# Attention scores in two 64-row tiles of TensorE's array instead of one 128-row tile

## Chip, cores, metric

One core of one Trainium2 chip. The metric is device microseconds of one execution of the whole kernel, median of three runs.

## What is computed

A pre-layernorm transformer layer: attention, then a mixture of experts. x is 8 x 512 x 128 (B, T, C), 16 heads of 8 channels, 8 experts with 512 hidden units, top 2.

```python
x = x + attn(layernorm(x), W_qkv, b_qkv, W_proj, b_proj)
x = x + ffn(layernorm(x), Wg, alpha, ln_w, ln_b, fc1_w, fc1_b, fc2_w, fc2_b)

# attn
logits = jnp.einsum('bthc,bshc->bhts', q, k) * scale      # scale = 8 ** -0.5
logits = jnp.where(causal[None, None], logits, -jnp.inf)
attn = jax.nn.softmax(logits, axis=-1)
output = jnp.einsum('bhts,bshc->bthc', attn, v)

# ffn, for each expert e
hdn = _layernorm(xf, ln_w[e], ln_b[e])
a = jax.nn.gelu(hdn @ fc1_w[e] + fc1_b[e], approximate=True)
out = out + (a @ fc2_w[e] + fc2_b[e]) * comb[:, e:e + 1]  # comb: top-2 gates times alpha
```

## The kernel before

Everything is float32 in effect. The scores are computed with bf16 matmuls: q and k are each split into three bf16 parts (`PARTS`), and six products of parts (`STACKED`) times 8 channels are stacked along the contraction, so that one matmul gives a head's scores. These are the "stacks": `stack_q` and `stack_k`, two buffers each (batch b uses b % 2), 128 partitions x 16 heads x 512 positions. Product p of channel d lies in row p + 9 d (`ROW_STEP`), the rows between are zeros. The last three rows (`MAX_ROW` = 125) hold minus one in `stack_k` and the three parts of the row's largest score in `stack_q`. SyncE's queue writes the stacks from `parts` with small DMAs (`stack_up`), six products for each of q and k and each half of the heads. At the start of the program the first ones are issued by ScalarE's queue (`BY_SCALAR`), after DVE and GpSimd have cleared the stacks (`init_stacks`, `init_second`).

The work is cut into G = 32 groups of 4 heads (`HPG`), four to a batch. A group passes twice over its scores:

- pass 1 (`pass1`, six pieces `LARGEST` to a group): queries lie along the partitions. For each of the four query blocks, with w = 512, 384, 256 or 128 keys, a matmul of the identity with `causal` (L661) puts the mask of the diagonal block into the PSUM bank, then one matmul to a head (L665, 125 rows) adds the scores, and DVE takes the largest of each row (L953). `scores` has four banks, two to a piece, used in turn: piece m waits until DVE is done with piece m - 2 (`s_max`).
- `max_parts` (POOL), `maxT` (PE L703, a bf16 transpose whose output is 48 columns wide), a copy on DVE (L959) and one DMA (`store_max`, L526) bring the largest scores into the last three rows of `stack_q`.
- pass 2 (`pass2`, units `UNIT`, 11 to a group): keys along the partitions. One matmul to a head (L682, 128 rows) gives score minus largest, ScalarE takes the exponential into `probs` (L829), POOL cuts the causal triangle out of the diagonal blocks (L1268). A unit of 4 or 3 blocks has one head, of 2 blocks two heads, of 1 block four.
- `pv` (L696): float32 matmuls of `v1` with `probs`, the four heads in four 32-column tiles of the array (`tile_position=(0, 32 * h)`), each in two instructions. Four to a group, one for each key block.

pass 2 and all other small matmuls share a ring of three PSUM banks (`banks`, `RING`): unit n waits until the exponential of the unit three places before it in the ring is done.

The order is written out by a table of ticks: one tick to a unit of pass 2, 11 to a group. Pass 1 of the pieces of group g stands at ticks 0, 2, 4, 6, 8, 10 (`SCORE_AT`), pass 2 of its unit u 24 ticks behind (`LAG`), its `pv` 7 ticks (`PV_LAG`) behind the last unit of a key block. Within a tick: pass 1, pass 2, `pv`, then what `extra` holds for this tick (layernorm, projections, splits and stacks of the next batch, output projection, gate and ranking of the batch done, `maxT`). Every engine walks this one list in order (`walk`). Once attention is through, 39 tiles of tokens go through the experts (L749 to L776, TensorE-bound, with a gap where the last batches' lists are awaited).

```python
            def pass2(n):
                g, u, w, heads = unit_of(n)
                b, hg = divmod(g, NG)
                wait_bank(pe, ("pass2", n))
```

TensorE's instructions take the tile of the array that the operands' partitions and the output's columns need: with 125 or 128 rows and 128 columns the whole array, `pv` 128 x 32 tiles, `maxT` a 128 x 64 tile.

## Time and profile before

| | |
|---|---|
| median of 3 runs | 569.75 us (568.06 to 572.97) |
| the profiled execution: its time, its span | 571.06 us, 568.9 us |
| its mean granted TensorE clock | 0.954 of full speed |
| TensorE matmuls busy (PE) | 488.9 us, 86% of the span |
| VectorE busy (DVE) | 362.7 us, 64% |
| ScalarE busy (ACT) | 323.3 us, 57% |
| GpSimd busy (POOL) | 342.2 us, 60% |

The span is the time from the first to the last instruction. PEld are TensorE's weight loads. A matmul's recorded duration holds the way through the array as well as its columns, so that matmuls that follow each other overlap in the records: how fast they stream is read from their starts, or from the chain of waits. "L682" is line 682 of the kernel.

### The profile page before, as it was taken

The numbers are of one execution on the slowest core, as the hardware profiler recorded it, in microseconds if no ns is written. First come the engines' busy times: TensorE is split into PE (matmuls) and PEld (weight loads), VectorE is DVE, ScalarE is ACT, GpSimd is POOL, SyncE is SP. The second block draws the span as 40 slices with busy tenths as digits, with TensorE's granted clock in tenths as the row PEclk, the third lists the DMA queues.
The fourth block names the chain that finished last, engine by engine and source line by source line (L and its number), as shares of the span: only waits on it lengthen the run. The fifth ranks groups of instructions, "written<-read, shape, count | busy, mean of one in ns | idle before, by whom it ended". The sixth has DMA issues, their size and how long they took to land.

```text
span 568.9 us, 11517 instructions
## 1 busy us (share of the span) xinstructions
PE 488.9 (86%) x3520; PEld 295.6 (52%) x3552; DVE 362.7 (64%) x900; ACT 323.3 (57%) x661; POOL 342.2 (60%) x550
## 2 busy tenths in 40 slices
PE   3489999999999999999899998787992999999930
PEld 1245444454444444444445453255881888888830
DVE  4577868789789789778889877732544522222216
ACT  2137776776666666676676676652550545555510
POOL 5854564477866867867767856745556454544420
PEclk9979999999999999999999999978996899999885
DMA  2313133134224224224214203166842776666339
GB/s 61 97 52 100 64 85 115 53 88 126 77 80 132 79 78 133 75 81 135 73 59 119 84 25 94 47 209 210 270 160 81 231 247 202 190 208 193 114 121 330
DMA packets 52722, 70.81 MB, mean 124 GB/s; under 512 B 11063, under 2 KB 38430, under 8 KB 52662
## 3 DMA queue, kind: packets, MB, share of 16 engines
q1 hardware_dynamic: 47478, 59.19, 34.3%
q0 software_dynamic: 4320, 8.53, 4.4%
q10 hardware_dynamic: 864, 2.36, 1.1%
q8 instruction: 29, 0.48, 0.3%
q14 instruction: 31, 0.25, 0.1%
HBM read 36.49 MB, written 20.94 MB: 101 GB/s over the span
## 4 chain that ended last, share of the span: by engine, by line
PE 62%; DVE 16%; issue 6%; DMA 5%; another core or an unknown queue 3%; POOL 3%; ACT 2%; SPq 2%; ACTq 0%; POOLq 0%; DVEq 0%
PE scores L759 11%; PE acc_bank L768 11%; PE acc_bank L696 9%; PE scores L665 8%; PE banks L682 8%; DVE row_max L953 6%; PE scores L661 4%; PE banks L632 3%; DVE z L911 3%; DMA y_in<-y_dram 2%; SPq L511 1%; PE banks L723 1%; PE banks L619 1%; PE banks L711 1%
## 5 line engine op out<-in xcount | busy, mean ns | idle before, releaser
L829 ACT ACTIVATE probs<-banks 128x512 f32<-128x512 f32 (+1 forms) x352 | 186.4, 559 | 86.3 <-PE banks L682 76.8
L953 DVE TENSOR_REDUCE row_max<-scores 128x2 f32<-128x1024 f32 (+2 forms) x192 | 196.5, 1040 | 53.7 <-PE scores L665 50.4
L1268 POOL TENSOR_SCALAR_AFFINE_SELECT probs<-probs 128x256 f32<-128x256 f32 (+1 forms) x192 | 92.4, 489 | 61.6 <-ACT probs L829 58.7
L682 PE MATMUL banks<-stack_q,stack_k 128*128 128x512 bf16 (+1 forms) x509 | 115.9, 300 | 2.2 <-ACT probs L829 1.0
L1298 POOL DMA_INDIRECT y_dram<-y,z_in x71 | 69.7, 982 | 74.6 <-DVE y L1137 61.3
L859 ACT ACTIVATE hidden<-scores,w_in 128x256 f32<-128x256 f32 (+1 forms) x156 | 63.2, 455 | 83.6 <-PE scores L759 29.9
L665 PE MATMUL scores<-stack_k,stack_q 125*128 125x256 bf16 (+3 forms) x512 | 103.7, 304 | 1.5
L696 PE MATMUL acc_bank<-probs,v 128*32 128x512 f32 (+3 forms) x1024 | 97.2, 454 | 0.2
L1243 POOL DMA_INDIRECT z_dram<-z,pos x64 | 64.0, 1001 | 32.5 <-DVE pos L1045 17.5
L768 PE MATMUL acc_bank<-hidden,w_in 128*128 128x256 f32 (+1 forms) x312 | 74.2, 380 | 7.2 <-issue 6.5
L759 PE MATMUL scores<-hdnT,w_in 128*128 128x256 f32 (+1 forms) x312 | 69.7, 367 | 1.4 <-ACT hdnT L852 0.7
L661 PEld LDWEIGHTS scores<-causal,ident_b 128*128 128x128 bf16 x352 | 24.7, 98 | 86.3 <-DVE row_max L953 55.1
L682 PEld LDWEIGHTS banks<-stack_q,stack_k 128*128 128x128 bf16 x512 | 45.3, 98 | 39.7 <-ACT probs L829 11.2
L768 PEld LDWEIGHTS acc_bank<-hidden,w_in 128*128 128x128 f32 x312 | 55.5, 200 | 15.5 <-issue 8.0
L759 PEld LDWEIGHTS scores<-hdnT,w_in 128*128 128x128 f32 x312 | 56.7, 196 | 9.1 <-issue 1.9
L661 PE MATMUL scores<-causal,ident_b 128*128 128x128 bf16 (+2 forms) x323 | 50.6, 238 | 11.7 <-DVE row_max L953 6.4
L1131 DVE TENSOR_SCALAR yT<-acc_bank,w_in 128x256 f32<-128x256 f32 (+1 forms) x39 | 17.8, 457 | 50.7 <-PE acc_bank L768 36.9
L1137 DVE TENSOR_TENSOR y<-banks,z_in 128x256 f32<-128x256 f32 (+1 forms) x39 | 15.6, 400 | 53.2 <-issue 30.5
L665 PEld LDWEIGHTS scores<-stack_k,stack_q 125*128 125x128 bf16 x512 | 42.8, 99 | 7.2 <-issue 0.3
L696 PEld LDWEIGHTS acc_bank<-probs,v 128*32 128x32 f32 x1024 | 20.7, 109 | 28.2 <-issue 20.7
L776 PE MATMUL banks<-ident,yT 128*128 128x128 f32 x71 | 14.8, 283 | 9.6 <-issue 8.8
L852 ACT ACTIVATE hdnT<-banks,w_in 128x256 f32<-128x256 f32 (+1 forms) x39 | 21.2, 543 | 1.8 <-PE banks L749 1.7
(161 smaller groups left out, 497.4 us busy)
## 6 DMA issues: line engine op xcount, KB each, us to landing
w_in<-in_wpack SPq DMA_DIRECT2D x39, 516.0 KB
o_dram<-oT SPq DMA_DIRECT2D x32, 256.0 KB
stack_k<-parts SPq DMA_DIRECT2D x95, 64.0 KB
stack_q<-parts SPq DMA_DIRECT2D x93, 64.0 KB
z_in<-z_dram SPq DMA_DIRECT2D x32, 132.0 KB
xt<-in_x SPq DMA_DIRECT2D x8, 256.0 KB, 3.8
onT<-o_dram SPq DMA_DIRECT2D x8, 256.0 KB
o_inv<-inv_dram SPq DMA_DIRECT2D x8, 256.0 KB
```

The source lines that it names most:

```text
L661: pe.matmul(cols[:, :, w - P:w], ident_b[:, :], causal[:, 0:per_bank, :], start=True, stop=False, skip_group_check=True)
L665: mm = pe.matmul(used[i // per_bank][:, i % per_bank, :], q[0:K1, hh, blk * P:blk * P + P], k[0:K1, hh, 0:w], start=False, stop=True, skip ...
L682: mm = pe.matmul(cols[:, i, :], k[0:K2, hh, blk * P:blk * P + P], q[0:K2, hh, blk * P:T], start=True, stop=True)
L696: mm = pe.matmul(acc_bank[32 * h:32 * h + 32, row * P:T], v1[:, b % 2, row, HPG * hg + h, :], p, start=(row == 0), stop=(row == PV_ORDER[- ...
L759: pe.matmul(half(scores[:, k, :], i), weights(i)[:, k * P:k * P + P], hdnT[:, i % 2, 0:rows_of(i)], start=True, stop=True)\
L768: mm = pe.matmul(half(acc_bank[:, :], i), weights(i)[:, F + k * C:F + k * C + C], hidden[:, i % 2, k, 0:rows_of(i)], start=k == 0, stop=k ...
L829: act.activation(probs_of(n), columns(n), ACT.Exp, scale=SCALE).then_inc(s_exp, 1)
L859: act.activation(hidden[:, i % 2, k, 0:rows_of(i)], half(scores[:, k, :], i), ACT.Gelu_apprx_tanh, bias=aux(i, 2 + k))\
L953: dve.tensor_reduce(largest, used, AX.X, ALU.max).then_inc(s_max, 1)
L1243: pool.indirect_dma_start(out=z_dram[:, :], out_offset=bass.IndirectOffsetOnAxis(ap=pos[:, b % 2, i:i + 1], axis=0), in_=z[:, b % 2, j, n, ...
L1268: pool.affine_select(out=diag, in_=diag, compare_op=ALU.is_ge, fill=0.0, base=0, pattern=[[0, diag.shape[1]], [1, P]], channel_multiplier= ...
L1298: pool.indirect_dma_start(out=y_dram[:, :], out_offset=bass.IndirectOffsetOnAxis(ap=z_in[:, i % Z_RING, n, ID:ID + 1].bitcast(U32), axis=0 ...
```

## The change

The two passes' score matmuls now contract over 64 rows and sit in two 64-row tiles of the array: heads 0 and 1 of a group of four in rows 0 to 63 (tile 0), heads 2 and 3 in rows 64 to 127 (tile 1). A channel's six products take 8 rows of the 64 (`ROW_STEP` = 8) and the largest-score rows are 47, 55 and 63 of a tile (`largest_rows`), so the stacks hold 8 places of heads instead of 16 and are half as large. The weights of q and k are permuted on the host to match.

Pass 1 uses all 64 rows, the largest-score rows of q being zero then: `stack_up` writes zeros there (`nothing`, two small DMAs for each half of the heads from the third batch on), `store_max` writes two DMAs instead of one, and `init_ones` is called for either buffer by itself, for the first one ahead of the first stacks. Each piece of pass 1 has a bank with heads of tile 0 and one with heads of tile 1, and the score matmuls alternate between them. The masks stay matmuls of the whole array, now two to each piece: 384 in all instead of 352.

In pass 2 the units of one head alternate between the tiles (heads 0, 2, 1, 3), and the units of one block hold two heads instead of four, so that a bank is written from one tile only: 12 units to a group instead of 11, 384 exponentials instead of 352. `LAG` is 26 ticks, and the places in the order are scaled by 12/11 (`ticks`).

```diff
-MAX_ROW = P - PARTS
-ROW_STEP = 9
-K1, K2 = MAX_ROW, MAX_ROW + PARTS
+HALF = P // 2
+ROW_STEP = 8
+MAX_ROW = HALF - ROW_STEP * (PARTS - 1) - 1
 HPG = 4
-
-BANKFUL = ((4, 1), (3, 1), (2, 2), (1, 4))
-UNIT = tuple((blocks, tuple(range(h, h + n))) for blocks, n in BANKFUL for h in range(0, HPG, n))
+HALVES = 2
+
+UNIT = ((4, (0,)), (4, (2,)), (4, (1,)), (4, (3,)), (3, (0,)), (3, (2,)), (3, (1,)), (3, (3,)),
+        (2, (0, 1)), (2, (2, 3)), (1, (0, 1)), (1, (2, 3)))
 UNITS = len(UNIT)
-LARGEST = tuple((blocks, tuple(range(h, h + n))) for blocks, n in ((4, 2), (3, 2), (2, 4), (1, 4))
-                for h in range(0, HPG, n))
+LARGEST = ((4, 1, 0), (4, 1, 1), (3, 1, 0), (3, 1, 1), (2, 2, 0), (1, 2, 0))
 SCORED = len(LARGEST)
 SCORE_AT = (0, 2, 4, 6, 8, 10)
-CUT_AT = (1, 3, 5, 7, 9, 10)
-CUT_OF = (2, 4, 5, 6)
+MASK_AT = (1, 3, 5, 7, 9, 11)
+MASKED_BY = (2, 4, 5, 6)
 
 ROW_END = tuple(max(u for u in range(UNITS) if UNIT[u][0] == blocks) for blocks in (4, 3, 2, 1))
 PV_ORDER = tuple(sorted(range(len(ROW_END)), key=lambda row: ROW_END[row]))
-LAG = 24
+PLACES = 11
+LAG = 26
...
+    def ticks(n):
+        return n * UNITS // PLACES
...
+            at(n + ticks(GROUP[name]), name, g)
...
-    at(0, "init_ones")
+    at(10, "init_ones", 1)
...
-    add(("k", 0), ("split", 0, 0, 0), ("stack", 0, 0, 0, 0), ("split", 0, 0, 1))
+    add(("k", 0), ("init_ones", 0), ("split", 0, 0, 0), ("stack", 0, 0, 0, 0), ("split", 0, 0, 1))
...
-            even = [sb_a(f"stack_{name}0", [P, H, T], BF16) for name in "qk"]
+            even = [sb_a(f"stack_{name}0", [P, H // HALVES, T], BF16) for name in "qk"]
...
+        def rows(t):
+            return slice(HALF * t, HALF * t + HALF)
+
+        def largest_rows(t):
+            return slice(HALF * t + MAX_ROW, HALF * t + HALF, ROW_STEP)
+
+        def loads_of(i, b):
+
+            return PRODUCTS * (b // 2 + 1) + (HALVES * (b // 2) if i == 0 else 0)
+
+        def place(g, h):
+
+            return h // 2, 2 * (g % NG) + h % 2
+
+        def stack_rows(i, b, half, product):
+
+            n = H // HALVES // 2
+            return stack[i][b % 2][product:P:ROW_STEP, n * half:n * half + n, :]
...
+                for t in range(HALVES):
+                    if b > 1 and i == 0 and part == 0:
+                        sp.dma_start(stack[0][b % 2][largest_rows(t), n * half:n * half + n, :],
+                                     nothing[:, :].rearrange("p (a t) -> p a t", a=1).broadcast_to([PARTS, n, T]))\
+                          .then_inc(s_stack[0][b % 2][half], 16)
                 for product in range(PRODUCTS):
                     if STACKED[i][product] == part:
-                        rows = slice(product, product + ROW_STEP * (D - 1) + 1, ROW_STEP)
-
-                        sp.dma_start(stack[i][b % 2][rows, H // 2 * half:H // 2 * (half + 1), :],
-                                     parts[P // 2 * half:P // 2 * (half + 1), i, part, :])\
+                        sp.dma_start(stack_rows(i, b, half, product),
+                                     parts[HALF * half:HALF * half + HALF, i, part, :])\
                           .then_inc(s_stack[i][b % 2][half], 16)
 
-            def init_ones():
-                sp.wait_ge(s_minus_set, 1)
-                for j in range(2):
-                    sp.dma_start(stack[1][j][MAX_ROW:K2, :, :],
-                                 minus[:, :].rearrange("p (a t) -> p a t", a=1).broadcast_to([PARTS, H, T]))\
-                      .then_inc(s_minus, 16)
+            def init_ones(j):
+                sp.wait_ge(s_minus_set, 2)
+                sp.wait_ge(s_zero[1][j], 1)
+                for t in range(HALVES):
+                    sp.dma_start(stack[1][j][largest_rows(t), :, :],
+                                 minus[:, :].rearrange("p (a t) -> p a t", a=1).broadcast_to([PARTS, H // HALVES, T]))\
+                      .then_inc(s_minus[j], 16)
...
 
-                sp.dma_start(stack[0][b % 2][MAX_ROW:K2, HPG * hg:HPG * hg + HPG, :], max_rows[:, g % 2, :])\
-                  .then_inc(s_mrow[g % 2], 16)
+                n = PARTS * NT * HPG // HALVES
+                for t in range(HALVES):
+                    sp.dma_start(stack[0][b % 2][largest_rows(t), 2 * hg:2 * hg + 2, :],
+                                 max_rows[n * t:n * t + n, g % 2, :]).then_inc(s_mrow[g % 2], 16)
...
+                if b < 2 and m % (NG * SCORED) == 0:
+                    pe.wait_ge(s_minus[b], 16 * HALVES)
                 blk = w // P - 1
                 q, k = stack[0][b % 2], stack[1][b % 2]
-                used = [scores[:, 2 * (m % 2) + i, 0:per_bank * w].rearrange("p (h w) -> p h w", w=w)
-                        for i in range(len(heads) // per_bank)]
+                used = [scores[:, 2 * (m % 2) + t, 0:per_bank * w].rearrange("p (h w) -> p h w", w=w) for t in range(HALVES)]
 
                 if m == 0:
                     pe.wait_ge(s_masks, 1)
-                for cols in used:
-                    pe.matmul(cols[:, :, w - P:w], ident_b[:, :], causal[:, 0:per_bank, :],
+                for t in range(HALVES):
+                    pe.matmul(used[t][:, :, w - P:w], ident_b[:, :], causal[:, 0:per_bank, :],
                               start=True, stop=False, skip_group_check=True)
-                for i, h in enumerate(heads):
-                    hh = HPG * hg + h
-                    mm = pe.matmul(used[i // per_bank][:, i % per_bank, :], q[0:K1, hh, blk * P:blk * P + P], k[0:K1, hh, 0:w],
-                                   start=False, stop=True, skip_group_check=True)
+                for j in range(per_bank):
+                    for t in range(HALVES):
+                        at_head = 2 * hg + first + j
+                        mm = pe.matmul(used[t][:, j, :], q[rows(t), at_head, blk * P:blk * P + P],
+                                       k[rows(t), at_head, 0:w], start=False, stop=True, skip_group_check=True)
                 mm.then_inc(s_pass1, 1)
...
-                    mm = pe.matmul(cols[:, i, :], k[0:K2, hh, blk * P:blk * P + P], q[0:K2, hh, blk * P:T],
+                    t, at_head = place(g, h)
+                    mm = pe.matmul(cols[:, i, :], k[rows(t), at_head, blk * P:blk * P + P], q[rows(t), at_head, blk * P:T],
                                    start=True, stop=True)
                 mm.then_inc(s_pass2, 1)
 
...
-                dve.memset(stack[0][0][0:MAX_ROW, :, :].bitcast(F32), 0.0).then_inc(s_zero[0][0], 1)
+                dve.memset(stack[0][0][:, :, :].bitcast(F32), 0.0).then_inc(s_zero[0][0], 1)
...
-                if len(heads) < HPG:
-                    diag = probs[:, u - 1:u + 1, 0:len(heads) * w]
-                    if len(heads) > 1:
-                        diag = diag.rearrange("p b (h w) -> p (b h) w", w=w)
-                else:
-                    diag = probs_of(n)
-                diag = diag[:, :, 0:P]
+                diag, pattern = probs[:, u - 1:u + 1, 0:P], [[0, 2], [1, P]]
+                if len(heads) > 1:
+                    diag = probs[:, u - 1:u + 1, 0:2 * w].rearrange("p b (h w) -> p b h w", w=w)[:, :, :, 0:P]
+                    pattern = [[0, 2]] + pattern
                 pool.affine_select(out=diag, in_=diag, compare_op=ALU.is_ge, fill=0.0, base=0,
-                                   pattern=[[0, diag.shape[1]], [1, P]], channel_multiplier=-1).then_inc(s_cut, 1)
+                                   pattern=pattern, channel_multiplier=-1).then_inc(s_cut, 1)
...
-    wq, wk = (w_qkv[i * C:i * C + C].reshape(2, 8, C // 16, C).transpose(0, 2, 1, 3).reshape(C, C) for i in range(2))
+    wq, wk = (w_qkv[i * C:i * C + C].reshape(2, 2, 2, 2, C // 16, C).transpose(0, 2, 4, 1, 3, 5).reshape(C, C) for i in range(2))
```

The first place is in steady attention, a stretch of TensorE's order in which two scored pieces, the units between them and `maxT` stand. L661 and L665 are mask and scores of pass 1, L682 pass 2, L696 `pv`, L703 `maxT`. Before:

```order
L661 MATMUL scores<-causal,ident_b 128x128 x2
L665 MATMUL scores<-stack_k,stack_q 128x512 x2
L682 MATMUL banks<-stack_q,stack_k 128x512 x2
L661 MATMUL scores<-causal,ident_b 128x128 x2
L665 MATMUL scores<-stack_k,stack_q 128x384 x2
L682 MATMUL banks<-stack_q,stack_k 128x512 x2
L696 MATMUL acc_bank<-probs,v 32x384 x4
L661 MATMUL scores<-causal,ident_b 128x128 x2
L665 MATMUL scores<-stack_k,stack_q 128x384 x2
L682 MATMUL banks<-stack_q,stack_k 128x384
L703 MATMUL banks<-ident_b,max_parts 48x128
L682 MATMUL banks<-stack_q,stack_k 128x384
```

The same place of the change, where these lines are L692, L697, L712, L726 and L733:

```order
L712 MATMUL banks<-stack_q,stack_k 128x512 x2
L692 MATMUL scores<-causal,ident_b 128x128 x2
L697 MATMUL scores<-stack_k,stack_q 128x384 x2
L712 MATMUL banks<-stack_q,stack_k 128x512
L726 MATMUL acc_bank<-probs,v 32x384 x4
L712 MATMUL banks<-stack_q,stack_k 128x512
L692 MATMUL scores<-causal,ident_b 128x128 x2
L697 MATMUL scores<-stack_k,stack_q 128x384 x2
L712 MATMUL banks<-stack_q,stack_k 128x384
L726 MATMUL acc_bank<-probs,v 32x256 x4
L733 MATMUL banks<-ident_b,max_parts 48x128
L712 MATMUL banks<-stack_q,stack_k 128x384
```

The two matmuls of 512 columns of pass 2 that stand together are heads 0 and 2, one in either tile; the next two have a `pv` between them, where before they stood together or the `pv` stood behind them. `maxT` now stands right behind a `pv`.

The second place is half a group earlier, the pieces and units of two blocks and one block. Before:

```order
L661 MATMUL scores<-causal,ident_b 128x512
L665 MATMUL scores<-stack_k,stack_q 128x128 x4
L682 MATMUL banks<-stack_q,stack_k 128x256 x2
L661 MATMUL scores<-causal,ident_b 128x128 x2
L665 MATMUL scores<-stack_k,stack_q 128x512 x2
L682 MATMUL banks<-stack_q,stack_k 128x256 x2
L682 MATMUL banks<-stack_q,stack_k 128x128 x4
L696 MATMUL acc_bank<-probs,v 32x512 x4
```

After:

```order
L692 MATMUL scores<-causal,ident_b 128x256 x2
L697 MATMUL scores<-stack_k,stack_q 128x128 x4
L712 MATMUL banks<-stack_q,stack_k 128x256 x4
L692 MATMUL scores<-causal,ident_b 128x128 x2
L697 MATMUL scores<-stack_k,stack_q 128x512 x2
L712 MATMUL banks<-stack_q,stack_k 128x128 x2
L726 MATMUL acc_bank<-probs,v 32x512 x4
L712 MATMUL banks<-stack_q,stack_k 128x128 x2
```

The mask of 512 columns is two of 256, and the four matmuls of 128 columns of pass 2 are two units with a `pv` between them.

On SyncE's queue, the DMAs at the turn to the stacks of batch 2. Before (L511 stacks, L526 largest scores, L533 output of `pv`):

```order
L526 DMA stack_q<-max_rows 3x16x128
L533 DMA o_dram<-oT 128x512
L511 DMA stack_q<-parts 8x8x512 x3
L526 DMA stack_q<-max_rows 3x16x128
L511 DMA stack_k<-parts 8x8x512 x3
L511 DMA stack_q<-parts 8x8x512 x2
```

After (L538, L556, L563; L533 now writes the zeros):

```order
L556 DMA stack_q<-max_rows 3x8x128 x2
L563 DMA o_dram<-oT 128x512
L533 DMA stack_q<-nothing 3x4x512 x2
L538 DMA stack_q<-parts 16x4x512 x3
L556 DMA stack_q<-max_rows 3x8x128 x2
L538 DMA stack_k<-parts 16x4x512 x3
L538 DMA stack_q<-parts 16x4x512 x2
```

Each stack DMA goes to 16 partitions with 4 places instead of 8 with 8, the one for the largest scores is two, and two of zeros stand ahead of the first stacks.

## Rows read from the trace of the kernel before

**Rows 1.** Page, busy us, share of the span, number of instructions.

```profile
PE 488.9 (86%) x3520; PEld 295.6 (52%) x3552; DVE 362.7 (64%) x900; ACT 323.3 (57%) x661; POOL 342.2 (60%) x550
```

**Rows 2.** Stretches: steady attention, all of attention, experts.

```profile
core 0: us, PE busy (x) PEld busy (x) DVE busy (x) ACT busy (x) POOL busy (x), PEclk, DMA share, GB/s
40.00:340.00 300.00, 286.40 (x2402) 141.03 (x2430) 249.27 (x550) 209.09 (x406) 203.16 (x378) 1.00 0.30 89
21.00:376.00 355.00, 330.39 (x2711) 161.02 (x2744) 288.21 (x673) 233.97 (x454) 238.33 (x442) 0.98 0.29 88
376.00:569.00 193.00, 151.56 (x795) 130.94 (x794) 65.84 (x210) 83.09 (x199) 89.20 (x90) 0.90 0.61 196
```

**Rows 3.** Groups by shape, 40 to 340 us: busy, mean ns, idle before.

```profile
L829 ACT ACTIVATE probs<-banks 128x512 f32<-128x512 f32 x200 | 112.5, 598 | 35.4 <-PE banks L682 30.7 <-remote 2.2 <-PE acc_bank L696 1.0
...
L829 ACT ACTIVATE probs<-banks 128x384 f32<-128x384 f32 x116 | 55.5, 489 | 42.9 <-PE banks L682 38.8 <-PE acc_bank L696 1.0
...
L682 PE MATMUL banks<-stack_q,stack_k 128*128 128x512 bf16 x114 | 39.0, 379 | 0.8 <-DMA stack_q<-max_rows 0.2
...
L665 PE MATMUL scores<-stack_k,stack_q 125*128 125x512 bf16 x116 | 34.6, 379 | 0.0
```

**Rows 4.** Chain that ended last, 195 to 199.5 us: start, us, what.

```profile
195.55 0.22 PE banks L682
195.77 0.11 PE scores L661 x2
195.88 0.33 PE scores L665 x2
...
197.72 0.78 PE acc_bank L696 x8
198.50 0.22 PE scores L661 x2
198.72 0.33 PE scores L665 x2
...
199.21 0.17 PE banks L703
```

**Rows 5.** Timeline of PE, 209 to 211.8 us: start, us, what.

```profile
208.76 0.38 PE L682 MATMUL banks<-stack_q,stack_k 128*128 128x512 bf16 x1
209.07 0.85 PE L696 MATMUL acc_bank<-probs,v 128*32 128x384 f32 x8
209.85 0.28 PE L661 MATMUL scores<-causal,ident_b 128*128 128x128 bf16 x2
209.97 0.49 PE L665 MATMUL scores<-stack_k,stack_q 125*128 125x384 bf16 x2
210.30 0.33 PE L682 MATMUL banks<-stack_q,stack_k 128*128 128x384 bf16 x1
210.56 0.24 PE L703 MATMUL banks<-ident_b,max_parts 128*48 128x128 bf16 x1
210.73 0.34 PE L682 MATMUL banks<-stack_q,stack_k 128*128 128x384 bf16 x1
210.99 0.64 PE L696 MATMUL acc_bank<-probs,v 128*32 128x256 f32 x8
```

**Rows 6.** Waits of the engines: total us, times, longest.

```profile
PEld scores L661 <- DVE row_max L953: 55.1, 90, 1.6
...
PEld banks L682 <- ACT probs L829: 11.2, 31, 0.8
```

**Rows 7.** Timeline, start of the program: POOL, SyncE's queue, first scores.

```profile
7.59 3.51 POOL L1203 MEMSET stack_k<- 125x4096 f32 x1 [1.21 <-DVE xn L911]
...
12.94 2.17 SPq L511 DMA_DIRECT2D stack_q<-parts  x3
...
21.09 0.37 PE L661 MATMUL scores<-causal,ident_b 128*128 128x128 bf16 x2 [5.01 <-DMA stack_q<-parts]
...
38.15 0.77 SPq L526 DMA_DIRECT2D stack_q<-max_rows  x1
```

More of the change, by code:

```diff
@@ L646, in pass1 @@
             def pass1(m):
-                g, u, w, heads, per_bank = largest_of(m)
+                g, u, w, per_bank, first = largest_of(m)
                 b, hg = divmod(g, NG)
@@ L818, in stack_up @@
                     if STACKED[i][product] == part:
-                        rows = slice(product, product + ROW_STEP * (D - 1) + 1, ROW_STEP)
-                        act.dma_start(stack[i][b % 2][rows, H // 2 * half:H // 2 * (half + 1), :],
-                                      parts[P // 2 * half:P // 2 * (half + 1), i, part, :])\
+                        act.dma_start(stack_rows(i, b, half, product),
+                                      parts[HALF * half:HALF * half + HALF, i, part, :])\
                            .then_inc(s_stack[i][b % 2][half], 16)
@@ L944, in pass1 @@
             def pass1(m):
-                g, u, w, heads, per_bank = largest_of(m)
+                g, u, w, per_bank, first = largest_of(m)
                 wait(dve, s_pass1, m + 1)
```

83 lines of the change are left out of this document (42 added, 41 removed).

## The prediction

> **What bounds the kernel now.** I read the busy shares first, then stretches, groups, the chain of waits, and a timeline of TensorE alone. Over the whole span no engine is full [rows 1], but the stretches part it: in steady attention TensorE is busy 286 of 300 us, DVE 249, ACT 209, POOL 203, at the full clock [rows 2]. All of attention is the 355 us from the first scores to the last `pv`; the 193 us of the experts behind it are not touched, so what attention gains or loses moves the end by as much. The groups show the dependence: ACT's exponentials wait for the pass 2 matmuls, and PE has next to no idle time before its own [rows 3]. The chain in a stretch without interruptions is made of PE pieces alone [rows 4]. So in attention TensorE's order decides, with DVE second: it is the wait for DVE's row maxima that TensorE's weight loads meet most, 90 times, and 11 us are waits for exponentials [rows 6]. In 32 groups of 11 us, every 0.1 us per group on PE is 3 us.
>
> How long a matmul holds PE is not its recorded 379 ns [rows 3] but its part of the chain: 0.22 us for 512 columns, 0.33 for two of 384, 0.11 for two masks of 128 [rows 4], that is 0.43 ns a column, 0.055 us per 128.
>
> **What tile switches cost.** The trace has three tile shapes: whole array, 128 x 32 (`pv`), 128 x 64 (`maxT`). Where the shape stays, the next matmul starts when the last one's columns are in: from the first of two scores of 384 columns at 209.97 to the pass 2 matmul at 210.30 are 0.33, twice 0.165. Where it changes, it starts later [rows 5]: 208.76 to 209.07 is 0.31 for 512 columns (0.09 over 0.22); 210.30 to 210.56 is 0.26 for 384 (0.095 over); 210.56 to 210.73 is 0.17 for 128 (0.115 over); 210.73 to 210.99 again 0.095 over. Two masks behind a `pv` take 0.22 in the chain instead of 0.11 [rows 4]. Five changes of different kinds, 0.09 to 0.115 each: the array first runs empty. I take 0.097. A change between 128 and 64 rows is not in this trace. From both sides: 0 if rows, unlike columns, need no emptying; 0.115 by the dearest seen, and 0.145, half as much again as the usual one, if the weight loads, which now run beside matmuls, have to come behind the emptying. The nearest rows are the ones above, and I take their 0.097. The Trainium skill (TensorEngine Tiling, Key Properties) has the rule that speaks against this change: changing the tiling mode, not just the tile, drains TensorE. The column changes here agree with it; no run here shows it for rows.
>
> **The change, part by part.**
>
> Pass 1, pairs. Each piece has as many matmuls in tile 0 as in tile 1, standing alternately and in different banks. That tiles run together is in the trace: the eight instructions of a `pv` of 384 columns take 0.78 us in the chain [rows 4], two rounds of 0.33 (float32) and 0.12 for the switch and lags, not eight times 0.33. Hidden then is the second of each pair: 2 x (0.22 + 0.165 + 0.11 + 0.055) = 1.10 us a group, less 8 lags of 0.015 (from the 0.02 us that the `pv` leaves): 0.98, times 32 = -31.4 us.
>
> Pass 2, pairs. Only heads directly behind each other help. The order puts a `pv` between most: 59 matmuls stand right behind one of the other tile, 23 of 512 behind 512, 25 of 256 behind 256, 11 mixed ones worth 1.2 us. 23 x 0.22 + 25 x 0.11 + 1.2 - 59 x 0.015 = 8.1: -8.1 us, an upper bound, since a second unit may wait for its bank.
>
> Masks. 384 instead of 352, but with the same columns (one of 512 becomes two of 256): nothing.
>
> Switches. Masks now stand in whole-array mode between two stretches of 64-row mode. Counted along the order from the first scores to the last `pv`, the tile shape changes 726 times instead of 315: +411, of which some twelve a group around the masks, the rest around projections and transposes; `maxT` behind a `pv` saves one. 411 x 0.097 = +39.9 us. Where PE waits for DVE at a mask long enough to run empty, the switch falls into the wait: I take a third of the 90 waits [rows 6], 30 x 0.1 = -3 us.
>
> ACT. One exponential of 128x512 (598 ns) becomes two of 256 columns. From 489 ns for 384 columns [rows 3] 128 columns are 0.109 us, so 256 cost about 0.38 and two 0.76: +0.16 a group, 5 us in all on an engine that is 70% busy in attention [rows 2]. It lies beside PE; were ACT's cover gone (bank ring late), at most these 5 us would show. POOL cuts the same elements in 192 instructions; DVE's maxima have the same shapes: 0.
>
> SyncE's queue. `store_max` becomes two DMAs: one took 0.77 us to issue, three stack DMAs 2.17 [rows 7]. At most +0.7 a group and four zero DMAs (3 us) a batch from the third on: 22 us of issue over 340 on a queue where no engine waits for it; `maxT` is followed by 8 ticks before its pass 2. What is late next if this fails is that pass 2's first unit, by tenths. Taken as 0, bound +3.
>
> Start. The stack to clear is half as long: 3.51 us of POOL becomes about 1.75, DVE's likewise. The first scores at 21.09 wait for stack DMAs, whose data come through the projections and splits, not through the clearing [rows 7]. `init_ones` needs the clearing (about 9.4 us) and is ahead of the stack DMAs at 12.94: it is done before. 0, bounds -1 and +2.
>
> Sum against the profiled execution's 571.06 us (span 568.9): -31.4 - 8.1 + 39.9 - 3 = -2.6, so 568.5. The median of the runs is 1.3 below that execution: 567.2, which I put at 567.5. Gain and loss, each some 40 us, cancel: that is the forecast. Its own range comes from 0.08 to 0.115 a switch (-7, +7) and half of pass 2's gain (+4): 559 to 579.
>
> **The rivals.**
>
> A, a change of rows is free. Then PE loses 39.5 us of work: 330 to 291 busy in attention, beside DVE's 288 [rows 2]. Two engines that full wait for each other: the 25 us by which 355 exceed PE's 330 would grow to some 38. 291 + 38 = 329, 26 less: about 544. For it: rows need no other output columns. Against: all changes seen cost alike.
>
> B, slower: the switch costs 0.145. Place: mask to first score, and score or pass 2 to mask, where weight loads that now run ahead under a matmul must follow the emptying. 411 x 0.145 = 60, less 39.5 = +20: about 589. The change is slower from 0.096 a switch up (39.5 / 411), so this decides quickly. For it: 0.115 behind `maxT`, where a 128-column load follows. Against: 0.11 behind `pv`, with the same load.
>
> C, the pairs do not overlap (a weight load of tile 1 waits for tile 0's matmul, or the half arrays are not used as two). +40 and no gain: about 607. Against it stand `pv`'s four tiles.
>
> D, other waits: the bank ring with 12 units and ACT or SyncE's queue late, +3 to +8: 573.
>
> **How the numbers follow.** Forecast 0.60, A 0.19, B 0.14, C 0.03, D 0.04. About 1% is what a measurement of this kernel tells from no change. The forecast's own share, centred 2 us below the median, parts into 0.20 faster by over 1%, 0.27 within, 0.13 slower. A gives 0.17 faster, 0.02 within; B and C 0.17 slower; D 0.02 and 0.02. Together 0.37 faster, 0.31 same, 0.32 slower. The range takes in A's centre and most of B: 544 to 588.
>
> **What would show it.** Right: in the timeline, two score matmuls of different tiles start within 0.02 us; mask to score and pass 2 to mask are each about 0.1 longer than the columns; PE still above 90% busy in steady attention, 11 us a group as before; the experts take 193 us. DVE's row maxima should wait as now. Wrong by A: no gap around masks, DVE above 88% busy, PE waiting for it. Wrong by B: gaps of 0.14 and more, DVE and ACT idler. Wrong by C: the second of a pair starts 0.2 us after the first. A fall of the granted clock in attention, now 1.00 there, would also break the sum; PE's idle is too short here for me to expect it.

## The result: slower by 5.9%, and what the profile after shows

The changed kernel takes 605.96 us (median of 10 runs, 599.7 to 612.83) where before takes 570.41 (10 runs, 568.06 to 573.64): ratio 1.059, interval 1.055 to 1.063. (The ratio leaves out the three longest of the change's ten runs, which is why the medians are 35.5 us apart and the ratio makes 34.) The forecast was 567.5 within 544 to 588; the time lies outside. Its runs also scatter by 13 us, those of before by 6. The profiled execution of the change took 609.4 us; its mean clock is 0.885, those of the timed ones 0.88 to 0.91. The experts take 195 us of it, where 193 were forecast and measured before: the loss is in attention, which goes from 355 to 392 us.

The page of the changed kernel, busy times and the slices of the clock and of PE, to be held against [rows 1] (matmuls busy 488.9 us and a mean clock of 0.954 before):

```profile
PE 517.6 (85%) x3584; PEld 271.1 (45%) x3584; DVE 365.7 (60%) x900; ACT 329.0 (54%) x693; POOL 337.3 (56%) x551
...
PE   3579998998999999899999999878797599999940
...
PEclk9599998959978999586997899979799599999985
```

PE is as full as before, though a good part of its score columns now stream beside others, and the clock has holes all through attention. Before, these slices read 9 from about 40 to 365 us. Stretches of the changed kernel, the second row that of [rows 2] from 40 to 340 us; the others lie inside it:

```profile
core 0: us, PE busy (x) PEld busy (x) DVE busy (x) ACT busy (x) POOL busy (x), PEclk, DMA share, GB/s
40.00:340.00 300.00, 280.22 (x2126) 106.29 (x2125) 221.72 (x488) 188.42 (x382) 176.90 (x325) 0.87 0.25 80
...
123.00:136.00 13.00, 13.00 (x71) 5.91 (x71) 6.64 (x25) 5.55 (x11) 5.02 (x8) 0.50 0.20 61
137.00:150.00 13.00, 11.46 (x110) 3.93 (x106) 12.16 (x32) 7.85 (x18) 8.70 (x19) 1.00 0.41 130
...
174.00:187.00 13.00, 13.00 (x71) 5.96 (x71) 6.59 (x25) 5.83 (x12) 5.25 (x8) 0.50 0.18 51
```

The granted clock is 0.87 over the 300 us where it was 1.00 [rows 2], and DVE did 222 us of work in them instead of 249. In 13 us at half clock (1.2 GHz) PE gets through 71 matmuls, in 13 us at the full clock (2.4 GHz) through 110, and then DVE is the one that is full. (These stretches lie at different places of a batch, so the two counts are no price of the clock.) Put together from all stretches, attention has 95 us at half clock between the first scores and the last `pv`, where before had 13. Each fall from 98.9 us on comes during a stop of TensorE of 1.1 to 3.0 us or within 2.5 us behind one; six stops of 1.0 to 1.3 us from 50 us on have no fall that close behind them. Before waits for z too, but for 0.8 us (the last time for 2.6, with a fall, at 369 us), and for the largest scores 0.2 us at most. Whether the stops are what does it is tested below.

At the full clock the pieces are those of the prediction. Timeline of PE in such a stretch (the line numbers are the change's: L692 masks, L697 scores, L712 pass 2, L726 `pv`):

```profile
206.64 1.13 PE L662 MATMUL banks<-xnT,wqkv_s 128*128 128x512 f32 x2
207.70 0.39 PE L712 MATMUL banks<-stack_q,stack_k 64*128 64x256 bf16 x2
208.02 0.28 PE L692 MATMUL scores<-causal,ident_b 128*128 128x128 bf16 x2
208.24 0.39 PE L697 MATMUL scores<-stack_k,stack_q 64*128 64x512 bf16 x2
208.46 0.27 PE L712 MATMUL banks<-stack_q,stack_k 64*128 64x128 bf16 x2
```

Two scores of 512 columns together take 0.39 us from the first start to the last end, as long as one took alone [rows 3]: the second starts 3 ns after the first, and the next matmul 0.22 us after it. From the masks to the scores are 0.22 us, before it was 0.12 [rows 5]: the switch between 128 and 64 rows costs 0.1 us like the others. Taking the time from one group's first row maximum to the next group's, in the four places of a batch, before has 11.3, 13.6, 10.2 and 8.4 us (batch 3), the change, where its clock is full, 11.9, 13.8, 10.6 and 8.7 (batch 4): 45.0 us for the batch against 43.5, 3.5% slower. The same cut through batches 2 to 6 of the change, from the first row maximum of one batch to that of the next, and one such batch of before:

```profile
92.80:145.70 52.90, 48.48 (x358) 18.50 (x360) 38.02 (x91) 30.86 (x64) 25.71 (x49) 0.84 0.24 75
145.70:196.70 51.00, 48.19 (x352) 18.29 (x352) 38.49 (x90) 30.64 (x63) 32.25 (x57) 0.83 0.26 82
196.70:241.80 45.10, 41.19 (x358) 16.24 (x356) 38.05 (x91) 30.82 (x63) 32.11 (x57) 1.00 0.28 91
241.80:300.10 58.30, 55.08 (x362) 19.62 (x362) 38.01 (x91) 31.82 (x64) 32.79 (x57) 0.74 0.25 80
300.10:347.90 47.80, 44.85 (x350) 17.95 (x352) 37.97 (x90) 30.19 (x62) 31.63 (x57) 0.89 0.24 78
```

```profile
181.20:224.60 43.40, 40.94 (x346) 20.29 (x348) 37.07 (x91) 30.06 (x59) 32.03 (x56) 1.00 0.32 95
```

These five batches take 255 us, before 218: nearly the whole loss of the profiled execution (38 us) lies in them, and the one with the full clock has 1.6 us of it. The other four are together 30 us over four times that one, 3 of them by longer stops at the largest scores. The remaining 27 us are what the half clock cost in this execution, an estimate from these rows.

Waits of the changed kernel:

```profile
POOL probs L1298 <- ACT probs L858: 101.7, 67, 4.6
ACT probs L858 <- PE banks L712: 101.3, 153, 3.5
DVE row_max L985 <- PE scores L697: 65.1, 77, 4.1
```

The other engines wait for PE. There is one new wait of PE itself, on SyncE's queue:

```profile
94.22 0.39 PE L697 MATMUL scores<-stack_k,stack_q 64*128 64x512 bf16 x2
97.61 0.39 PE L712 MATMUL banks<-stack_q,stack_k 64*128 64x512 bf16 x2 [3.00 <-DMA stack_q<-max_rows]
```

and that queue in the same stretch:

```profile
88.45 0.54 SPq L538 DMA_DIRECT2D stack_k<-parts  x1
89.04 0.58 SPq L563 DMA_DIRECT2D o_dram<-oT  x1
89.72 3.72 SPq L538 DMA_DIRECT2D stack_k<-parts  x6
93.54 0.57 SPq L571 DMA_DIRECT2D onT<-o_dram  x1
94.16 0.59 SPq L572 DMA_DIRECT2D sums<-o_dram  x1
94.80 1.60 SPq L556 DMA_DIRECT2D stack_q<-max_rows  x2
```

The largest scores are issued at 94.80 behind eighteen other DMAs on end (the last ten are shown), take 1.60 us to issue instead of 0.77 [rows 7], and pass 2 of this group, due at 94.6, starts at 97.61. There are five such stops, 8.1 us. Before has sixteen DMAs at this place, issues its one at 93.88, and its TensorE waits for it, too: for 0.18 us at 96.87.

So two suspects: the clock, and SyncE's queue, which may or may not be what brings the clock down.

### The profile page after: what moved, and what is told of

Its sections match the earlier page's. It is cut to its first block, busy times and chain, and to the rows that moved or that the text cites. A ratio compares the mean times of both kernels' runs of the same rounds, so it can differ in the third digit from the quotient of the medians.

```text
span 607.3 us, 11739 instructions
## 1 busy us (share of the span) xinstructions
PE 517.6 (85%) x3584; PEld 271.1 (45%) x3584; DVE 365.7 (60%) x900; ACT 329.0 (54%) x693; POOL 337.3 (56%) x551
## 4 chain that ended last, share of the span: by engine, by line
PE 64%; DVE 12%; SPq 8%; issue 7%; DMA 5%; ACT 2%; POOL 1%; another core or an unknown queue 0%; ACTq 0%; POOLq 0%; DVEq 0%
PE acc_bank L726 10%; PE acc_bank L798 10%; PE scores L789 10%; PE banks L712 9%; PE scores L697 6%; PE scores L692 6%; SPq L538 5%; DVE row_max L985 4%; PE banks L662 3%; DVE z L940 3%; PE banks L753 2%; DMA y_in<-y_dram 2%; SPq L556 2%; PE banks L741 1%; PE banks L649 1%
## 5 line engine op out<-in xcount | busy, mean ns | idle before, releaser
L858 ACT ACTIVATE probs<-banks 128x512 f32<-128x512 f32 (+2 forms) x384 | 190.9, 529 | 109.5 <-PE banks L712 101.3
L712 PE MATMUL banks<-stack_q,stack_k 64*128 64x256 bf16 (+3 forms) x512 | 122.8, 319 | 9.5 <-DMA stack_q<-max_rows 8.1
L726 PE MATMUL acc_bank<-probs,v 128*32 128x512 f32 (+3 forms) x1024 | 106.0, 491 | 1.5 <-POOL probs L1298 1.3
L798 PE MATMUL acc_bank<-hidden,w_in 128*128 128x256 f32 (+1 forms) x312 | 72.3, 375 | 8.2 <-issue 6.0
L692 PE MATMUL scores<-causal,ident_b 128*128 128x128 bf16 (+1 forms) x384 | 66.2, 257 | 12.9 <-DVE row_max L985 7.9
L712 PEld LDWEIGHTS banks<-stack_q,stack_k 64*128 64x128 bf16 x512 | 38.3, 97 | 83.1 <-ACT probs L858 40.7
L697 PE MATMUL scores<-stack_k,stack_q 64*128 64x256 bf16 (+3 forms) x512 | 72.9, 324 | 0.0
L789 PE MATMUL scores<-hdnT,w_in 128*128 128x256 f32 (+1 forms) x312 | 71.3, 373 | 1.4 <-ACT hdnT L881 0.7
L692 PEld LDWEIGHTS scores<-causal,ident_b 128*128 128x128 bf16 x384 | 23.7, 100 | 54.0 <-DVE row_max L985 24.8
L726 PEld LDWEIGHTS acc_bank<-probs,v 128*32 128x32 f32 x1024 | 21.5, 113 | 39.2 <-issue 27.6
L697 PEld LDWEIGHTS scores<-stack_k,stack_q 64*128 64x128 bf16 x512 | 19.9, 95 | 30.8 <-issue 19.4
L806 PE MATMUL banks<-ident,yT 128*128 128x128 f32 x71 | 14.7, 281 | 10.2 <-issue 9.4
```

Source lines behind the costliest of these rows:

```text
L692: pe.matmul(used[t][:, :, w - P:w], ident_b[:, :], causal[:, 0:per_bank, :], start=True, stop=False, skip_group_check=True)
L697: mm = pe.matmul(used[t][:, j, :], q[rows(t), at_head, blk * P:blk * P + P], k[rows(t), at_head, 0:w], start=False, stop=True, skip_group_ ...
L712: mm = pe.matmul(cols[:, i, :], k[rows(t), at_head, blk * P:blk * P + P], q[rows(t), at_head, blk * P:T], start=True, stop=True)
L726: mm = pe.matmul(acc_bank[32 * h:32 * h + 32, row * P:T], v1[:, b % 2, row, HPG * hg + h, :], p, start=(row == 0), stop=(row == PV_ORDER[- ...
L789: pe.matmul(half(scores[:, k, :], i), weights(i)[:, k * P:k * P + P], hdnT[:, i % 2, 0:rows_of(i)], start=True, stop=True)\
L798: mm = pe.matmul(half(acc_bank[:, :], i), weights(i)[:, F + k * C:F + k * C + C], hidden[:, i % 2, k, 0:rows_of(i)], start=k == 0, stop=k ...
```

## The experiments

Each kernel was timed in turn with the kernel before on one chip; times are medians of 4 runs, ratios are to before. Each edit is to the changed kernel unless it says otherwise.

**a1, SyncE's queue as short as it was.** It leaves out the DMAs of zeros and the largest scores of tile 1.

```diff
-                    if b > 1 and i == 0 and part == 0:
-                        sp.dma_start(stack[0][b % 2][largest_rows(t), ...], nothing...)
...
-                for t in range(HALVES):
+                for t in range(1):
                     sp.dma_start(stack[0][b % 2][largest_rows(t), 2 * hg:2 * hg + 2, :], ...
```

> The changed kernel without the 24 DMAs of zeros and with only the first of the two DMAs of store_max (left out: the largest scores of tile 1, and the clearing of the largest-score rows). Theory Q (SyncE's queue is the cause: its late store_max stops PE, and everything else follows from these stops): PE no longer waits for stack_q<-max_rows (8.1 us in 5 waits in the changed kernel), the falls of the granted clock in attention go with them, and the time is near 571 us. Theory C (the granted clock is the cause, and it falls because the array streams less in each stretch: pairs take half the time and the switches leave it empty): the 8 us of waits go, with them perhaps the three falls that came right behind such a wait (some 10 us), but the falls behind the transposes of z stay, with half clock for 40 us or more in attention: 585 to 597 us.

Measured: 587.8 us, ratio 1.033 (1.025 to 1.041): of the change's 34 us over before, 19 are left. The clock over 40 to 340 us is 0.94, and attention has 44 us at half clock left, with falls at 42, 165, 196, 244, 292 and 384 us. Theory Q, which wanted 571, falls; C's 585 to 597 holds it. The queue is worth its 8 us and some of the falls behind them.

**a2, more for the array to stream.**

```diff
-                for t in range(HALVES):
-                    pe.matmul(used[t][:, :, w - P:w], ident_b[:, :], causal[:, 0:per_bank, :],
-                              start=True, stop=False, skip_group_check=True)
+                for _ in range(2):
+                    for t in range(HALVES):
+                        pe.matmul(used[t][:, :, w - P:w], ident_b[:, :], causal[:, 0:per_bank, :],
+                                  start=True, stop=False, skip_group_check=True)
```

> The changed kernel with each pair of masks written twice (the same values, started afresh, nothing left out): 384 more whole-array matmuls in a mode that is on anyway, so no more switches; 0.88 us of streaming a group, 28 us in all. Theory C: the array streams more, the clock stays up through attention (mean 0.95 instead of 0.90), and the time is 572 + 8 + 28, some 600 to 608: no slower than the changed kernel in spite of 28 us more work. Theory Q, or a clock that does not depend on what the array does: falls as before, 606 + 28 = 634 us.

Measured: 600.0 us, ratio 1.055 (1.049 to 1.061). The same stretch as in the fences above, of this kernel:

```profile
40.00:340.00 300.00, 285.60 (x2581) 123.63 (x2578) 232.83 (x513) 201.38 (x403) 189.99 (x350) 1.00 0.28 87
```

Not one fall from 33 to 391 us, although SyncE's queue still stops PE for 1.8 and 2.1 us. With 28 us more columns for TensorE the kernel is no slower than the change (1.055 against 1.059, intervals that overlap). The clock follows what the array does. The 28 us are an upper bound for what the half clock cost: at the full clock a batch of this kernel takes 46.0 us where the change's takes 45.0, so that part of the added columns is hidden.

**a3, the pairs undone, the 64-row tiles kept.**

```diff
-                        mm = pe.matmul(used[t][:, j, :], q[rows(t), at_head, blk * P:blk * P + P],
-                                       k[rows(t), at_head, 0:w], ...
+                        mm = pe.matmul(used[t][:, j, :], q[rows(0), at_head, blk * P:blk * P + P],
+                                       k[rows(0), at_head, 0:w], ...
...
-                    mm = pe.matmul(cols[:, i, :], k[rows(t), at_head, ...], q[rows(t), at_head, ...],
+                    mm = pe.matmul(cols[:, i, :], k[rows(0), at_head, ...], q[rows(0), at_head, ...],
```

> The changed kernel with both matmuls of each pair in tile 0 (heads 2 and 3 get the scores of heads 0 and 1): the pairs are undone, the 726 switches stay. The pairs' gain was 39.5 us of PE time at full clock. Theory C: the array streams longer, the clock stays at 1.00 in attention, the time is 571 + 40 + 8, some 610 to 620 us. If the falls come from the switches alone, they stay and the time is 606 + 40, some 640 to 650.

Measured: 631, 649, 745 and 767 us in four runs, with mean clocks of 0.89, 0.85, 0.72 and 0.70. Neither theory had such a spread, so that the one run inside a range (649) supports none. Stretches of the profiled one (745 us):

```profile
40.00:210.00 170.00, 169.07 (x712) 55.38 (x712) 69.89 (x122) 67.27 (x131) 49.36 (x104) 0.50 0.14 43
212.00:300.00 88.00, 86.78 (x658) 35.58 (x656) 71.34 (x160) 59.20 (x117) 60.30 (x106) 1.00 0.29 92
301.00:470.00 169.00, 169.00 (x742) 58.46 (x740) 77.59 (x201) 66.57 (x129) 68.19 (x118) 0.50 0.15 49
```

TensorE is busy 169.07 of 170 us and yet has half clock all that time, falls again at 300 us without any idle ahead of it, and keeps half clock for another 169 of 169 busy microseconds. So half clock needs no idle time here: it comes and stays with matmuls over 64 of 128 rows, one after another, though not always, as the two shorter runs show. That C had expected more time at the full clock from longer streaming was wrong: how many rows stream counts, not only how long the matmuls last. The Trainium skill (TensorE: Matmul & The Clock Gate, What's actually happening) says that the clock gate is set by how busy TensorE has been recently; by the profile's busy share these rows disagree with it, and they decide: busy with half the rows was not enough. Why the clock rose at 211 us and fell at 300, in the same work, stays open.

**a6 and a9, whole-array matmuls in the change's order, without and with the switches.** a6 contracts all 128 rows in every score matmul (the values are a sum of two heads' scores):

```diff
-                        mm = pe.matmul(used[t][:, j, :], q[rows(t), at_head, blk * P:blk * P + P],
-                                       k[rows(t), at_head, 0:w], ...
+                        mm = pe.matmul(used[t][:, j, :], q[:, at_head, blk * P:blk * P + P],
+                                       k[:, at_head, 0:w], ...
```

and the same in pass 2. a9 is a6 with the masks in two column tiles:

```diff
-                    pe.matmul(used[t][:, :, w - P:w], ident_b[:, :], causal[:, 0:per_bank, :], ...)
+                    for c in range(0, P, HALF):
+                        pe.matmul(used[t][c:c + HALF, :, w - P:w], ident_b[:, c:c + HALF],
+                                  causal[:, 0:per_bank, :], ..., tile_position=(0, c))
```

> The changed kernel with its score matmuls over all 128 rows as one tile (each head gets the sum of its own and its partner's scores, so the values are not the reference's): stacks, order, units and SyncE's queue of the changed kernel, but neither 64-row tiles nor pairs; 285 changes of tile shape in attention. If the clock falls because half the rows stream, or because of pairs and switches, it stays at 1.00 here through attention even though SyncE's queue still stops PE for 1 to 3 us: 570 to 582 us. If the stops by SyncE's queue are what brings it down, it falls here too: 585 us or more.

> The same with each mask in two 128 x 64 tiles side by side (same columns to stream): 666 changes of tile shape instead of 285, all with 128 rows. 381 x 0.097 = 37 us of empty array more. Theory S (the empty time at the switches brings the clock down): falls in attention, 620 to 650 us. Theory R (matmuls over 64 of 128 rows count for less than whole ones; one tile alone kept half clock for 195 us at a stretch though TensorE was never idle): clock 1.00 in attention and 605 to 618 us.

Measured: a6 581.4 us, ratio 1.015 (1.010 to 1.020); a9 598.3 us, ratio 1.046 (1.042 to 1.050). Stretch of a6, then its new wait:

```profile
40.00:340.00 300.00, 273.64 (x2346) 140.37 (x2378) 247.16 (x537) 206.53 (x421) 198.45 (x364) 1.00 0.28 89
```

```profile
PE banks L712 <- DMA stack_q<-max_rows: 10.0, 7, 3.1
```

and of a9:

```profile
40.00:340.00 300.00, 288.87 (x2535) 128.78 (x2559) 232.69 (x511) 201.82 (x401) 188.60 (x348) 1.00 0.27 86
```

a6 has SyncE's stops, 10.0 us of them and one of 3.1, and the idle waits for z (1.0 us each), and the clock stays at 1.00 up to the last wait for z (2.5 us, a fall at 378 us, as before has one): stops like those of the change don't bring it down by themselves. The stops are about the size of its 1.5%. a9 has 666 changes of tile shape instead of 285, and again the clock stays at 1.00: the emptying at switches alone doesn't bring it down either. Theory S falls, R stands. a9 costs 17 us more than a6, less than the 37 of 381 x 0.097, since part of the switches falls into waits that a6 has anyway: its time was 7 us under what R had expected.

**a4, the masks in 64-row tiles too.** A mask is cut into two matmuls of 64 columns over 64 rows, so that no whole-array matmul stands between the scores. `mask_w` has an identity of 64 for either half of the queries; its last row is used for "all keys of the second half masked":

```diff
-                for t in range(HALVES):
-                    pe.matmul(used[t][:, :, w - P:w], ident_b[:, :], causal[:, 0:per_bank, :], ...)
+                for part in range(2):
+                    for t in range(HALVES):
+                        at_col = w - P + HALF * part
+                        pe.matmul(used[t][:, :, at_col:at_col + HALF], mask_w[rows(t), part, :],
+                                  mask_m[rows(t), part:part + 1, :].broadcast_to([HALF, per_bank, HALF]),
+                                  start=part == 0, ...)
```

> The changed kernel with the masks in 64-row tiles too (nothing left out): the mask of a 128 x 128 block is two matmuls of 64 columns in the tile of its head, side by side with the other tile's. Tile shapes change 376 times in attention instead of 726, and the masks stream half as long: PE's sum falls by 34 + 14 = 48 us to about 259 us, below DVE's 288. At full clock attention would be bound by DVE: 540 to 550 us. Theory C with streaming as the measure: still less streaming, so falls as many or more, half clock for 75 us or more of attention, 570 to 590 us. If the empty time at switches is the measure, the falls go: 540 to 550 us.

Measured: 577.0 us (572.9 to 589.4), ratio 1.014 (1.003 to 1.024). 8 us over before instead of 34, and with a7 below (1.012) the best that the 64-row tiles did:

```profile
40.00:340.00 300.00, 252.78 (x2790) 115.24 (x2787) 252.89 (x545) 207.31 (x432) 201.60 (x375) 0.92 0.27 90
```

PE is busy 253 of 300 us, DVE now as long, and the clock is 0.92; attention has eleven falls, ten of them of 3 to 7 us, and 68 us at half clock. The 48 us less on PE, by the expectation's sum, gave 26. It falls as often as expected of C; the full-clock price is not reached.

**a8 and a7, the queue relieved, then fillers.** a8 is a4 with the zeros as a step of their own (`clear`, ticks 10 and 27 of a batch) and `o_load` at 49 instead of 45. a7 is a8 with four matmuls of `ones_b` (512 columns each) into the claimed bank ahead of the waits for `s_xn` and `s_z`:

```diff
+    for b in range(2, B):
+        at(NG * UNITS * (b - 1) + 10, "clear", b, 0)
+        at(NG * UNITS * (b - 1) + 27, "clear", b, 1)
...
             def turn_normal(b):
                 claim(("zT", b))
+                fill(("zT", b), 4)
```

> Masks in 64-row tiles, and SyncE's queue relieved with nothing left out: the zeros are written 4 to 6 ticks earlier as steps of their own, the load of the output for the projection stands 4 ticks later, behind the largest scores. With masks in 64-row tiles the time was 577 us, with 1 to 3.4 us stops at stack_q<-max_rows. These stops (about 12 us, and the falls behind them, 5 to 10 us) should go: 557 to 567 us. If the clock falls as often from streaming little, it stays at 570 or above.

> The same with four filler matmuls of 512 columns (0.88 us) on TensorE ahead of each wait for the layernorm's xn and z (1.0 to 1.7 us idle, the idle stretches right before most falls): they burn idle time and write into the bank that is claimed already. Theory R or S: fewer falls, 5 to 10 us faster than without them. If the clock doesn't depend on what streams in that stretch: the same or up to 5 us slower.

Measured: a8 584.3 us (ratio 1.022, 1.017 to 1.027), a7 578.4 (1.012, 1.008 to 1.017). a8 missed: PE's stops at the largest scores went from 12.4 us (a4) to 8.9, and the longest grew from 3.4 to 5.0. At the end of batch 1 sixteen DMAs still stand on end ahead of the largest scores, which are issued at 95.65 (a4: 95.77). The fillers hit: 6 us faster than a8, timed beside it, and half clock in attention falls from 75 to 34 us, though they only add work where TensorE waits anyway. That is the same finding as a2's at a lower price. Against a4, timed with another set, there is no gain to be told (1.012 and 1.014).

**b1 to b4, all pairs adjacent.** b1 changes one number, `PV_LAG` 7 to 8, so that `pv` no longer parts the two units of pass 2. b2 adds `clear`, `o_load` at 49 and the k stacks of the second half 8 ticks later; b3 adds a4's masks, b4 a7's fillers.

```diff
-PV_LAG = 7
+PV_LAG = 8
...
-SECOND_HALF = ((29, 30, 31), (32, 33, 34))
+SECOND_HALF = ((29, 30, 31), (40, 41, 42))
```

> The changed kernel with PV_LAG 8 instead of 7, nothing else: pv stands behind the second unit of a tick pair instead of between the two, so nearly all units of pass 2 find their partner in the other tile directly behind them, and tile shapes change 658 times instead of 726. Worth 0.6 us of pairs and 0.2 us of switches a group at full clock, 25 us. Theory R (the clock falls where matmuls over one 64-row half stream alone; pairs use all rows): lone half-array matmuls nearly vanish, the falls in attention become few, and the time is 606 - 25 - 20 or more: 555 to 575 us. If every fast, short stream lowers the clock (less time streaming, paired or not): the falls are as many or more, 580 to 600 us.

> PV_LAG 8 and SyncE's queue relieved, nothing left out: the zeros are steps of their own 4 to 6 ticks earlier, the load of the output stands 4 ticks later, and the six k stacks of the second half stand 8 ticks later, behind the largest scores. The stops of TensorE at stack_q<-max_rows (8 to 12 us, one of 3 to 5 us at the end of batch 1) should be below 3 us in all: 8 to 12 us faster than PV_LAG 8 alone.

> As before this, and the masks in pairs of 64-row tiles: 418 changes of tile shape, all streams of the scores and masks paired. PE's sum is some 240 us, below DVE's 288. At full clock DVE sets the pace, 540 to 550 us. If the clock is a matter of how little streams, it falls more often than with whole-array masks and the time is 560 to 580 us.

> As before this, and four filler matmuls of 512 columns over the whole array ahead of each wait for the layernorm's xn and z, which gained 6 us with the other order. The same again if falls begin at these waits (3 to 8 us faster than without), 0 if there are none left.

Measured: b1 596.2 us (ratio 1.043, 1.034 to 1.052), b2 583.7 (1.029, 1.021 to 1.037), b3 589.2 (1.030, 1.025 to 1.034), b4 588.0 (1.032, 1.029 to 1.035). Stretches of b1, b2 and b3, 40 to 340 us, one fence each:

```profile
40.00:340.00 300.00, 275.56 (x2222) 104.09 (x2220) 230.56 (x509) 191.76 (x397) 185.06 (x341) 0.93 0.26 85
```

```profile
40.00:340.00 300.00, 276.97 (x2307) 106.46 (x2304) 235.10 (x517) 197.93 (x410) 193.34 (x357) 0.96 0.28 88
```

```profile
40.00:340.00 300.00, 257.79 (x2631) 104.92 (x2632) 236.25 (x518) 196.91 (x410) 192.63 (x358) 0.92 0.27 89
```

b1 is 25 us over before where the change is 34, a gain of 9 us and not of 30 to 50, and attention still has 65 us at half clock. That is in the range of the expectation's second theory, but b1 didn't do what it was built for. Of the 512 matmuls of pass 2 only 176 start within 20 ns of one beside them, where the change has 142 (those of pass 1 all do, in both). Projections, transposes and `maxT` still stand between many units, and those of one block hardly ever overlap. Of the 256 matmuls of 512 and 384 columns, 134 have one of the other tile directly beside them in the order (54 in the change), but only 74 start with it (44): often the second has no free bank yet. One such place (PEld are the weight loads):

```profile
52.25 0.75 PE L712 MATMUL banks<-stack_q,stack_k 64*128 64x512 bf16 x2
```

```profile
52.61 0.09 PEld L712 LDWEIGHTS banks<-stack_q,stack_k 64*128 64x128 bf16 x1 [0.42 <-ACT probs L858]
```

The two take 0.75 us instead of 0.39, since the second's weights wait for an exponential. So most halves of pass 2 still stream alone, and b1 does not decide whether lone halves (theory R) or every short stream, paired or not, lowers the clock. b2's queue edit hit: TensorE's stops at the largest scores go from 4.4 us to 0.1, half clock from 65 to 31 us, and its ratio is 1.4% lower (8 us; 12 by the medians). b3 missed widely: the masks that gained 26 us with `PV_LAG` 7 gained nothing with 8 (1.029 and 1.030), with the clock at 0.92 instead of 0.96 and 79 us of attention at half clock. b4 gained nothing that can be told from b3. None of the twelve beats the kernel before.

## Why the prediction was wrong, point by point

- *TensorE bounds attention, and what it gains or loses moves the end.* Right for the clock's fall. Work of TensorE came to the end only in part, though: the switches below, and a2's masks.
- *A switch between 128 and 64 rows costs 0.097 us.* Right. The traces have 0.095 to 0.1 from mask to scores and 0.1 from pass 2 to mask, and rival A (free) is out. The rule of the Trainium skill that a change of tiling mode drains TensorE (TensorEngine Tiling, Key Properties) holds for rows as the trace shows it for columns. Rival B (0.145) is out too. The term was oversized in time, though: with whole-array matmuls 381 switches cost 17 us of end-to-end time (a9 against a6), not 37. The sum had taken 3 us off for what falls into waits.
- *Pairs: -31.4 and -8.1 us.* The mechanism is right, the lag of a second matmul is 3 ns instead of the 15 that I took. Rival C is out. What the pairs gave end to end is less (below).
- *SyncE's queue: 0, bound +3.* Wrong. The row of the first batch (`store_max` issued at 38.15 with room behind it) told nothing of the end of a batch, where the queue has sixteen DMAs on end before and eighteen after. That no engine waits for it was a misreading: [rows 3] have 0.2 us of TensorE's idle time before pass 2 put down to this DMA, and they are the 0.18 us at this very place, so there was no slack. The 22 us of more issue are the second DMAs of `store_max` alone; with the zeros it is 41 (64 x 0.752 + 24 x 0.718 - 32 x 0.766). In a6, with the clock at 1.00 and whole-array matmuls, the change's order and queue cost 1.5%, some 9 us, with 10.0 us of stops of PE.
- *ACT: two exponentials of 256 columns for one of 512.* 393 ns each measured, 380 worked out: right, and hidden.
- *The clock stays at 1.00.* This is the step that failed: "PE's idle is too short here for me to expect it". I had judged the clock by idle time alone, one line among the things that would break the sum, with no chance and no price. What the array has to do in its busy time is what changed: half the rows, or all rows for half the time. In the profiled execution 95 us of attention ran at half clock, at a cost of some 27 us by the batches above. a2 shows the same from the other side: 28 us of added whole-array masks bring the clock back to 1.00, and the time stays what it was.

The sum, by the ratios times 570: +9 for order and queue (a6), +17 for the switches (a9 beyond a6), which makes 26; the change has 34. The 8 us that remain are the clock's loss less the pairs' gain. The clock cost some 27 us in the profiled execution, which is 3.5 us over the median, so some 23 to 27; the pairs then gave 15 to 19 of their 39.5. With the clock at 1.00 the change would have taken some 580 us: inside the range, but 12 us above the forecast, since neither the switches nor the pairs counted in full and the queue cost what was put at nothing. These splits are worked out, not measured by themselves.

What isn't settled: how much of a fall is due to lone halves and how much to short pairs (in b1 most of pass 2 stayed alone, and pairs with free banks were not tried), what part the stops have in a fall when half the rows stream, and why a3 rose to the full clock once for 88 us.

## What to carry to other kernels

Packing two 64-row matmuls side by side did halve their time, to within 3 ns, but here it brought TensorE's clock down: price a fall of the granted clock, one level against the other, whenever a change has fewer rows of the array stream, or for a shorter time. A pair needs both its banks free: standing one behind the other in the order is not enough (b1). Masks or other whole-array matmuls between packed ones cost two switches of 0.1 us each; packing them too gave 26 us in one order (a4) and nothing in another (b3). Ahead of a wait that is there anyway, a few filler matmuls into a claimed bank gave 6 us in one of two kernels (a7, not b4). And a queue with next to no waits can have no slack: look at the smallest one, and compare when its DMA lands with when its reader starts, at the most crowded place of the loop, not at the first.

## What the runs showed that I had not expected

- Half clock with TensorE busy 338 of 339 us (the two stretches of a3), and a fall at 300 us with no idle time right ahead of it.
- Idle stops of 1 to 3 us like those ahead of the change's falls leave the clock at 1.00 when the matmuls use all 128 rows (a6), and 666 switches do too (a9).
- 28 us of redundant matmuls in attention cost no time (a2): the clock stayed up with them.
- Of 134 large matmuls of pass 2 with a partner directly beside them in the order, 74 run together with it (b1); often the second still waits for its bank.
